# The query-key weight product as three f32r products, from parts kept in the staging tile

**Profiler page.** One profiled execution on the slowest core, in us unless ns is written; L12 is line 12 of the kernel. 1 busy time (PEld: TensorE's weight loads), 2 busy tenths in 40 slices (PEclk: granted clock), 3 DMA queues, 4 the chain that ended last, 5 costly groups with the idle time before them and its releaser, 6 DMA issues.

```text
span 1278.5 us, 19916 instructions
## 1 busy us (share of the span) xinstructions
PE 1209.2 (95%) x7190; PEld 941.9 (74%) x7222; DVE 823.6 (64%) x1318; ACT 681.1 (53%) x1042; POOL 450.7 (35%) x336
## 2 busy tenths in 40 slices
PE   7798999999999999999899999999999999989995
PEld 5465666666666666566788888877888888878885
DVE  5876696978777887873867777764444444522433
ACT  2445565656556564747587777765555555530111
POOL 5554546465554555521200000002544444430000
PEclk8798999999999999998899999999999999999998
DMA  4644364554545454531134334337455555354661
GB/s 126 144 95 115 84 160 103 121 145 108 138 99 138 117 150 101 150 84 68 32 130 134 116 116 151 121 116 235 135 169 162 167 173 173 107 201 126 236 230 49
DMA packets 121792, 170.32 MB, mean 133 GB/s; under 512 B 47026, under 2 KB 76147, under 8 KB 121715
## 3 DMA queue, kind: packets, MB, share of 16 engines
q1 hardware_dynamic: 120818, 168.74, 45.8%
q10 hardware_dynamic: 896, 0.56, 0.1%
HBM read 72.26 MB, written 37.75 MB: 86 GB/s over the span
## 4 chain that ended last, share of the span: by engine, by line
PE 52%; DVE 2%; ACT 2%; issue 1%; POOL 1%; DMA 1%; POOLq 0%; ACTq 0%; DVEq 0%; SPq 0%
PE ring L408 8%; PE ring L409 8%; PE ring L410 8%; PE ring L1509 6%; PE tail L408 4%; PE tail L409 3%; PE tail L410 3%; PE tail L1509 2%; PE ring L1415 2%; PE ring L1422 1%; PE ring L1432 1%; PE ring L1353 1%; PE tail L1364 1%; PE tail L1422 1%; PE ring L1336 1%
## 5 line engine op out<-in xcount | busy, mean ns | idle before, releaser
L1067 DVE TENSOR_REDUCE mx<-ring 128x4 f32<-128x512 f32 (+2 forms) x192 | 197.8, 1040 | 79.4 <-PE ring L1338 77.8
L799 ACT ACTIVATE pt<-ring 128x1024 f32<-128x1024 f32 (+1 forms) x192 | 169.2, 882 | 140.7 <-PE ring L1353 128.8
L679 POOL TENSOR_SCALAR_AFFINE_SELECT pt<-pt 128x512 f32<-128x512 f32 x128 | 82.2, 643 | 253.9 <-ACT pt L799 253.9
L1336 PE MATMUL ring<-qks 96*128 96x384 f32 (+3 forms) x512 | 139.6, 361 | 4.8 <-DMA qks<-stg 2.2
L1353 PE MATMUL ring<-qks 98*128 98x256 f32 (+3 forms) x512 | 130.6, 357 | 8.7 <-ACT lat L750 4.3
L1353 PEld LDWEIGHTS ring<-qks 98*128 98x128 f32 x512 | 76.3, 192 | 66.6 <-DVE mx L1067 25.9
L704 POOL TENSOR_TENSOR hl<-hid,hh 128x512 fp32r<-128x512 f32 x64 | 82.6, 1301 | 78.2 <-ACT hh L894 78.2
L1336 PEld LDWEIGHTS ring<-qks 96*128 96x128 f32 x512 | 91.9, 199 | 15.8 <-ACT pt L799 6.1
L1364 PE MATMUL tail<-pt,va 128*32 128x512 f32 (+3 forms) x1024 | 97.2, 453 | 5.6 <-POOL pt L679 3.7
L1176 DVE SCALAR_TENSOR_TENSOR hid<-ring,bias_e,gate 128x512 f32<-128x512 f32 x64 | 47.9, 748 | 83.3 <-ACT gate L888 49.4
L1509 PE MATMUL ring<-eo,c 128*128 (+1 forms) x384 | 88.1, 379 | 0.0
(11 more groups left out here) (223 smaller groups left out, 3122.2 us busy)
## 6 DMA issues: line engine op xcount, KB each, us to landing
qks<-stg SPq DMA_DIRECT2D x384, 128.0 KB, 2.4
c_dram<-c2s SPq DMA_DIRECT2D x32, 512.0 KB, 4.9
c<-c_dram SPq DMA_DIRECT2D x32, 512.0 KB, 6.0
sl_dram<-sls SPq DMA_DIRECT2D x32, 256.0 KB, 3.4
wg<-in_wg SPq DMA_DIRECT2D x16, 512.0 KB, 5.6
wu<-in_wu SPq DMA_DIRECT2D x16, 512.0 KB, 6.2
wd<-in_wd SPq DMA_DIRECT2D x16, 512.0 KB, 7.1
sl<-sl_dram SPq DMA_DIRECT2D x16, 512.0 KB, 4.9
```

Source lines behind the costliest of these rows:

```text
L679: nc.gpsimd.affine_select(out=m, in_=m, compare_op=ALU.is_ge, fill=0.0, base=0, pattern=[[0, GH], [1, P]], channel_multiplier=-1).then_inc ...
L799: nc.scalar.activation(pt[j % 2][:, h:h + heads, 0:n], heads_of(tile, heads, n), ACT.Exp, scale=SCALE).then_inc(empty, 1)
L1067: nc.vector.tensor_reduce(out=mx[:, g, i, h:h + heads], in_=heads_of(tile, heads, (i + 1) * P), axis=AX.X, op=ALU.max).then_inc(empty, 1)
L1336: nc.tensor.matmul(scores[:, h, :], qks[0:KS_ROWS, g, h0 + h, 0, i * P:(i + 1) * P], qks[0:KS_ROWS, g, h0 + h, 1, 0:n], start=(h == k), st ...
```

**Old kernel.**

| what | value |
|---|---|
| median of three runs | 1278.4 us |
| the profiled execution's own time | 1280.28 us |
| its span in the trace | 1278.5 us |
| TensorE busy in 300 to 420 us | 115.79 of 120 us, granted clock 1.00 |
| VectorE, ScalarE, GpSimd busy there | 97.43, 70.95, 64.58 us |
| weight product (L1322), two instructions for each of 32 groups | first at 26.8 us, last at 540.1 us |
| `khi` (L778), 128x512 | 638 ns |
| `klo` (L669), 128x512 | 1286 ns |
| `qhi` (L784), `qlo` (L1061), 128x512 | 694 ns, 741 ns |
| ScalarE copy of 128x1024 to f32r (L741, one seen at 305.60 us) | 1.06 us |
| GpSimd subtraction of 128x1024 to f32r (L690) | 2409 ns |
| VectorE max reduction of 128x512 ahead of the `neg` transposes (seen at 330.42 us) | 0.68 us |
| `neg` transposes (L1344), TensorE idle ahead of them in 100 to 540 us | 4.7 us in all, 4.6 of it until the negated maxima |

**Task.**

```python
q_lat = q_lat * cos + _rotate_half(q_lat) * sin      # (8, 16, 512, 32): batch, head, token, latent
k_lat = k_lat * cos + _rotate_half(k_lat) * sin
q_for_k = q_lat @ wqk_w.T + wqk_b                    # the product that is changed: 32x32 weights per head
att = jnp.einsum('bhql,bhkl->bhqk', q_for_k, k_lat) * L ** (-0.5)
```

**Modification.** The product is made from a high and a low part of the weights and of the rotated queries: high times high, low times high, high times low, each in f32r. The weights are split once at the start. The queries' parts are made by the instructions that made the keys' parts, which now take 128x1024 elements instead of 128x512, and lie in the two slots of the staging tile that the parts of the product's result overwrite later. The product waits for `klo` instead of the sum, and it, `qhi` and `qlo` stand 1.75 slots later in their engines' lists. `cos` no longer waits for the product to have read `rope`.

```diff
-PE_AT = {"lat": -20.25, "wqk": -11.75, "max": 0, ...
-ACT_AT = {..., "khi": -12.1, "qhi": -12.1, ...
-DVE_AT = {..., "cos": -16.75, "qlo": -10.75, "max": -1.36, "negmax": 5.55, ...
+PE_AT = {"lat": -20.25, "wqk": -10.0, "max": 0, ...
+ACT_AT = {..., "khi": -12.1, "qhi": -10.35, ..., "wq": -29.9, ...
+DVE_AT = {..., "wq": -28.7, ..., "cos": -16.75, "qlo": -9.0, "max": -1.36, "negmax": 5.55, ...
...
+    wql = place("wql", [P, P], f32r, wq_at)
+    wqh = place("wqh", [P, P], f32r)
...
                 elif name == "klo":
                     g = st[2]
                     pool.wait_ge(k_high, group(b, g))
-                    nc.gpsimd.tensor_tensor(out=stg[g % 2][:, 3, :], in0=rope[:, 1, :], in1=fp(stg[g % 2][:, 2, :]),
+                    nc.gpsimd.tensor_tensor(out=stg[g % 2][:, 0:4:3, :], in0=rope[:, :, :], in1=fp(stg[g % 2][:, 1:3, :]),
                                             op=ALU.subtract).then_inc(k_low, 1)
...
+                elif name == "wq":
+                    act.wait_ge(in_small, IN_SMALL * 16)
+                    nc.scalar.activation(wqh[:, :], wq[:, :], ACT.Copy).then_inc(wq_split, 1)
...
-                    nc.scalar.activation(stg[g % 2][:, 2, :], rope[:, 1, :], ACT.Copy).then_inc(k_high, 1)
+                    nc.scalar.activation(stg[g % 2][:, 1:3, :], rope[:, :, :], ACT.Copy).then_inc(k_high, 1)
...
+                elif name == "wq":
+                    dve.wait_ge(wq_split, 1)
+                    nc.vector.tensor_tensor(out=wql[:, :], in0=wq[:, :], in1=fp(wqh[:, :]), op=ALU.subtract).then_inc(wq_split, 1)
...
                     dve.wait_ge(k_low, group(b, g, 0))
-                    if group(b, g, 0):
-                        read = ("wqk", b, g - 1) if g else ("wqk", b - 1, G - 1)
-                        dve.wait_ge(misc_filled, misc_count(read))
                     nc.vector.tensor_tensor(out=rope[:, :, :], in0=lat[:, :, :], in1=cos2, op=ALU.mult).then_inc(cosed, 1)
...
                 elif name == "wqk":
-                    pe.wait_ge(roped, group(b, st[2]))
-                    nc.tensor.matmul(misc[:, :], wq[:, :], rope[:, 0, :], start=True, stop=True).then_inc(misc_filled, 1)
+                    g = st[2]
+                    if group(b, g, 0) == 0:
+                        pe.wait_ge(wq_split, 2)
+                    pe.wait_ge(k_low, group(b, g))
+                    mm3(misc[:, :], wqh[:, :], wql[:, :], stg[g % 2][:, 1, :], stg[g % 2][:, 0, :], True, True).then_inc(misc_filled, 1)
```

More of the change, by code:

```diff
@@ L32 @@
 UNIT_SLOTS = GROUP_SLOTS / len(MAX_UNITS)
-PE_AT = {"lat": -20.25, "wqk": -11.75, "max": 0, "neg": 10.25, "exp": 13.25, "v": 13.8, "pv": 15.75, "yT": 27.75, "yTT": 53.0, "cproj": 55.0, "wv": -12.2, "seT": 6}
-ACT_AT = {"xth": -37.25, "lat": -21.0, "khi": -12.1, "qhi": -12.1, "neg": 9.07, "exp": 12.74, "y": 22.75, "yTT": 52.1, "apply": 66.25, "wlat": -30, "senorm": -2, "seT": 7, "seh": 7.1}
-DVE_AT = {"xtl": -29.5, "blat": -28.9, "kvrows": -28.8, "shuffle": -20.05, "cos": -16.75, "qlo": -10.75, "max": -1.36, "negmax": 5.55, "v": 12.25, "yT": 25.4, "cproj": 53.6, "ln": 57.75, "wlat": -29, "wv": -16.5, "sestat": -16.6, "sescale": -8.7, "sel": 8.5}
+PE_AT = {"lat": -20.25, "wqk": -10.0, "max": 0, "neg": 10.25, "exp": 13.25, "v": 13.8, "pv": 15.75, "yT": 27.75, "yTT": 53.0, "cproj": 55.0, "wv": -12.2, "seT": 6}
+ACT_AT = {"xth": -37.25, "lat": -21.0, "khi": -12.1, "qhi": -10.35, "neg": 9.07, "exp": 12.74, "y": 22.75, "yTT": 52.1, "apply": 66.25, "wlat": -30, "wq": -29.9, "senorm": -2, "seT": 7, "seh": 7.1}
+DVE_AT = {"xtl": -29.5, "blat": -28.9, "kvrows": -28.8, "wq": -28.7, "shuffle": -20.05, "cos": -16.75, "qlo": -9.0, "max": -1.36, "negmax": 5.55, "v": 12.25, "yT": 25.4, "cproj": 53.6, "ln": 57.75, "wlat": -29, "wv": -16.5, "sestat": -16.6, "sescale": -8.7, "sel": 8.5}
 POOL_AT = {"sin": -23.56, "add": -21.69, "klo": -19.17, "mask": 5.44, "bias": 42}
@@ L64, in order @@
                     add(0, (name, b, c))
-            elif name not in ("wv", "wlat", "blat", "kvrows", "senorm", "sestat", "sescale") or b == 0:
+            elif name not in ("wv", "wlat", "wq", "blat", "kvrows", "senorm", "sestat", "sescale") or b == 0:
                 add(SPAN * b, (name, b))
@@ L181, in block_kernel @@
     maskb = place("maskb", [P, GH, P], bf16)
+    wq_at = at[0]
     wq = place("wq", [P, P], f32)
+    wql = place("wql", [P, P], f32r, wq_at)
+    wqh = place("wqh", [P, P], f32r)
     bwq = place("bwq", [P, 1], f32)
@@ L319, in block_kernel @@
     pool_ready = sem("pool_ready")
+    wq_split = sem("wq_split")
     setup_dve = sem("setup_dve")
```

**After the run.** New time over old: 1.1174, so slower.

The kernel after takes 1427.8 us (median of 4 runs, 1423.4 to 1434.9) against 1280.4 us before (4 runs). The recorded ratio is 1.1174 (95% interval 1.1128 to 1.1221), slower; it is not formed from the two medians, which divide to 1.115. The profiled execution takes 1434.86 us, its span is 1433.1 us, 154.6 us longer than that of the profiled execution before.

A forecast was written before the change was run, and what follows sets the result against it. TensorE was taken to bound the attention stage. Waits of 53 and 26 us (79 us), against 10 us saved and some 15 us of old waits swallowed, were put near 52 us, to 1330 us, range 1290 to 1365.

The forecast's parts named there:

- a step which TensorE can't start is mostly time lost: Attention stage: TensorE is busy for 115.8 of 120 us, so a step it can't start is mostly time lost.
- three f32r products save 10 us over the float32 one: Weight product on TensorE: 0.69 us instead of 1.01, 0.32 us a group, about 10 us over 32 groups.
- the product waits 2 to 2.6 us in 24 of 32 groups for the low parts on GpSimd, 53 us: Weight product on TensorE: low parts end near 341.8, after TensorE reaches it; uncovered in 24 groups, about 53 us.
- the forecast's own two times at which TensorE gets to the product: TensorE reaches the product's new place at about 340.2, or 339.2 without the old product.
- The value projection covers one group of each batch: In each batch's first group the value projection, 3 us, stands ahead of the product and covers its wait.
- the low part, standing behind the negated maxima, would hold the bank and cost 26 us in all 32 groups: VectorE: the query's late low part delays the transposes of the maxima, 0.8 us in 32 groups, 26 us.
- 15 us of old waits would swallow some of the new: TensorE: waits it has already, swallowed by the new ones, some 15 us to set against the loss.
- The way to the other side: ScalarE and GpSimd run ahead once TensorE is held, parts come in time: only 10 us left, 1268 us; faster 0.14.
- from the last latent matmul to the end of the low parts: ScalarE and GpSimd: after the last latent matmul at 336.20, the low parts end near 341.8.

**Why the prediction was right in its direction and wrong in its size.**

The forecast was 1330 us, in a range of 1290 to 1365 us; the kernel after takes 1427.8 us. The main cause is double. After the change the weight product waits for its operand's parts, and the low part of its result stands too late in VectorE's list. Four kernels part them, with ratios to the kernel before: 1.0065 with neither (the float32 product and the high part of its result in their later places), 1.0667 with the late low part as well, 1.0683 with the wait for the parts but the low part in its old place, 1.1174 with both. Of 1280 us the wait for the parts is worth 65 us (1.1174 less 1.0667) with the low part late and 79 us (1.0683 less 1.0065) with it in its old place; the late low part is worth 63 us (1.1174 less 1.0683) with that wait and 77 us (1.0667 less 1.0065) without it. Together they make 142 us of the 150 us that the ratio 1.1174 gives; the rest, 8 us, came with the later places of the product and of the high part alone.

- That a step which TensorE can't start is mostly time lost, as it was busy for 115.8 of 120 us: right. In the trace after, its waits for the parts, the eviction and the transposes and the lower clock make up the loss.
- That three f32r products save 10 us over the float32 one: not seen. The product held TensorE for 0.79 us instead of 1.01 in one group, which would be 7 us in 32, but with the three products and larger part instructions in, and the wait for the parts out, the kernel took 1361.5 us, beside 1363.5 us for the kernel before with only the three later places. This was measured with the low part late; in the order of before it wasn't tried.
- That the product waits 2 to 2.6 us in 24 of 32 groups for the low parts on GpSimd, 53 us: right to the mechanism and the count, but that the sum agrees is in part luck. The trace after has 54.5 us in 24 waits. Of these, 17.1 us are the waits of the first three groups, at the start, where the product had waited 8.9 us before too. The other 21 are of 0.99 to 2.54 us and make 37.4 us (the forecast's own two times at which TensorE gets to the product give 1.6 to 2.6 us). The value projection covers one group of each batch as forecast, but the last one and not the first. In time the wait is worth more than its own length, 65 to 79 us. With the low part in its old place the traces with and without the three products and their wait are 76.5 us apart: 40.7 us are idle time of TensorE, and 35.8 us are busy time, at a mean granted clock of 0.942 instead of 0.975.
- That the low part, standing behind the negated maxima, would hold the bank and cost 26 us in all 32 groups: the step that failed. The direct wait was of that order, 15.6 us after (31.5 us with the three later places alone) against 5.2 us before. But the late low part was worth 63 to 77 us: the prediction followed it only to the bank, and not to the transfers that wait for it. Once a batch (numbers of one batch) the low part starts 6.3 us after the high part is done, then come 8.4 us of stacking transfers, and behind them in the same queue the load of the next transposed input. The load had no time to spare in the kernel before, where ScalarE already waited 23.0 us for it in all. After, ScalarE waits 54.9 us and TensorE 45.2 us behind it. With the load moved ahead of those transfers alone the wait fell to 4.0 us and the time from 1427.8 to 1376.6 us; with the low part alone put back it fell to 6.6 us and the time to 1367.7 us.
- That 15 us of old waits would swallow some of the new: not seen. Before, TensorE's waits for the product's operand, for the evicted latents and for the maxima were 18.8 us in all, and its idle time grew by 98.7 us. The forecast's terms (53 and 26 less 10 and 15) add up to 54 us and not to its 52, which changes nothing.
- What was priced at nothing: TensorE's clock. The granted clock in the stretch from 300 to 420 us fell from 1.00 to 0.81, and over the whole span TensorE was busy for 55.9 us more, of 154.6 us that the profiled execution is longer. The clock is a consequence: with the load early it was 0.88 to 0.92 between 60 and 660 us, and with the waits filled as well, with ten products a group that nobody reads, 0.99 to 1.00, but the time was 1382.4 us beside 1376.6 us without them. The Trainium skill, in "TensorE: Matmul & The Clock Gate", Part 1, puts it so: "the default state is throttled, and activity releases the throttle"; this pair of runs agrees.
- The way to the other side, that the parts come in time once TensorE is held: it didn't happen. On ScalarE the parts come behind the latents of another group, which TensorE makes, so when TensorE is held they are held with it; from the last latent matmul to the end of the low parts it is 5.6 us, as forecast.

**What to carry to other kernels.**

When a step is moved in an engine's list, follow every one of its readers, to the last transfer that stands behind it in a queue: here a move of 1.75 slots on VectorE cost more in a load that has nothing to do with it (51 us came back with the load alone moved) than in the bank that it holds. The first thing to read is the slack of what comes last in the queue; a wait that is already seen on a side engine (ScalarE for the load, 23.0 us) says that there is none. And a product that was ready early because it needed little should not be made to wait for parts that come last, to save 0.2 us of its own length.

**What the runs showed of the hardware.**

A stall of TensorE costs more than its length. After the wait of 6.62 us in the timeline after, a matmul of 96x512 takes 0.63 us where it took 0.40 us ahead of it. These are rows of the timeline after, the first from ahead of the wait and two from behind it (start and length in us):

```profile
367.40 0.40 PE L1346 MATMUL ring<-qks 96*128 96x512 f32 x1
...
389.83 0.63 PE L1346 MATMUL ring<-qks 96*128 96x512 f32 x1
...
395.92 0.63 PE L1346 MATMUL ring<-qks 96*128 96x512 f32 x1
```

At 403.00 us the rows are at the faster length again: four matmuls of 98x256 take 0.72 us there, as at 375.20 us. The granted clock is 1.00 from 374 to 382 us, 0.50 from 388.7 to 398 us, 0.51 from 398 to 402 us, where TensorE is busy without a break, and 1.00 from 402 to 410 us. These are its two levels, 1.2 and 2.4 GHz, and what the mean of 0.81 from 300 to 420 us is made of.

Shorter waits do it too. The wait of 2.53 us for the parts that ends at 414.73 us is followed by the slower length again:

```profile
417.19 0.63 PE L1346 MATMUL ring<-qks 96*128 96x512 f32 x1
```

And with the load moved ahead of the stacking transfers, where TensorE waited for another engine at most 2.53 us at a time between 60 and 660 us, the granted clock there was still 0.88 to 0.92.
